# A gather by one-hot matmuls: in every other quad a second row unit is spread by the tensor engine

**Profile.** The page is one execution under the profiler, slowest core; times in us unless marked ns, Lnnn a source line. Parts: engine busy times, 40 slices in busy tenths (PEclk is TensorE's granted clock), DMA queues, the critical chain, the costliest instruction groups (busy, mean ns, idle before and its releaser), DMA issues. The chain is left out here.

```text
span 4683.9 us, 75502 instructions
## 1 busy us (share of the span) xinstructions
PE 3856.3 (82%) x26950; PEld 1947.8 (42%) x26998; DVE 3287.2 (70%) x4277; ACT 1860.6 (40%) x3203; POOL 1704.8 (36%) x2099
## 2 busy tenths in 40 slices
PE   2888877888659997499995999999998669858976
PEld 2433433334158775377774233223332423332322
DVE  7687887787767676666663688778877558636854
ACT  1322222222025443100000688778877257516730
POOL 0122222222244235211210566656655346425620
PEclk6898989898659998699997899999999879987987
DMA  0000000000065456323334999999996599579922
GB/s 29 10 27 28 18 18 28 18 27 19 18 207 172 157 178 207 100 96 113 102 101 109 230 244 245 227 236 223 241 232 167 158 216 242 103 122 230 243 93 99
DMA packets 343951, 624.12 MB, mean 133 GB/s; under 512 B 177996, under 2 KB 230028, under 8 KB 337444
## 3 DMA queue, kind: packets, MB, share of 16 engines
q1 hardware_dynamic: 318868, 547.22, 44.3%
q10 hardware_dynamic: 12432, 38.55, 4.5%
q0 software_dynamic: 12288, 33.57, 2.2%
HBM read 463.71 MB, written 155.45 MB: 132 GB/s over the span
## 5 line engine op out<-in xcount | busy, mean ns | idle before, releaser
L2068 POOL TENSOR_SCALAR g_kw<-g_kw 128x512 f32<-128x512 f32 x1536 | 956.9, 647 | 708.1 <-ACT g_kw L2050 631.0
L2050 ACT ACTIVATE g_vw<-ps,l_index 128x512 f32<-128x512 f32 x1536 | 968.6, 684 | 303.6 <-PE ps L2110 303.3
L2087 DVE SCALAR_TENSOR_TENSOR g_prod<-g_vw,ps 128x1024 f32<-128x1024 f32 x768 | 903.1, 1217 | 246.0 <-PE ps L2125 245.7
L2110 PE MATMUL ps<-g_coord,l_spread 80*128 80x512 f32 x1920 | 683.6, 455 | 123.6 <-DMA g_coord<-coords 123.2
L2110 PEld LDWEIGHTS ps<-g_coord,l_spread 80*128 80x128 f32 x1920 | 315.9, 196 | 823.8 <-ACT g_vw L2050 639.8
L1926 PE MATMUL ps<-o_planes,o_w 128*128 128x512 f32 x2304 | 571.9, 410 | 30.0 <-DVE o_planes L1826 16.3
L2125 PE MATMUL ps<-g_kw,g_img 32*32 32x512 f32 x12288 | 470.2, 630 | 77.6 <-DVE g_prod L2087 41.2
L1926 PEld LDWEIGHTS ps<-o_planes,o_w 128*128 128x128 f32 x2304 | 442.0, 193 | 153.8 <-issue 16.3
L2076 DVE TENSOR_SCALAR g_kw<-g_rows,l_index 128x1536 f32<-128x1536 f32 x384 | 390.9, 1018 | 150.3 <-DMA g_rows<-whole 150.2
L2135 PE MATMUL ps<-g_prod,l_fold 128*32 128x512 f32 x3072 | 425.0, 624 | 5.7 <-DVE g_prod L2087 4.7
L750 PE MATMUL ps<-l_rows_p,l_sel 72*128 72x512 bf16 x768 | 275.1, 446 | 177.5 <-DVE l_seen L617 87.1
(11 more groups left out here) (312 smaller groups left out, 4943.4 us busy)
## 6 DMA issues: line engine op xcount, KB each, us to landing
g_rows<-whole SPq DMA_DIRECT2D x1536, 192.0 KB, 11.9
coords<-o_parts SPq DMA_DIRECT2D x32, 1024.0 KB, 3.9
l_x<-xcur SPq DMA_DIRECT2D x24, 1024.0 KB, 7.0
g_coord<-coords ACTq DMA_DIRECT2D x84, 256.0 KB
l_token<-taken SPq DMA_DIRECT2D x149, 128.0 KB
given<-l_y SPq DMA_DIRECT2D x149, 128.0 KB
coords<-o_parts SPq DMA_DIRECT2D x32, 512.0 KB, 5.6
gathered<-g_res SPq DMA_DIRECT2D x48, 256.0 KB, 20.9
```

What stands on the lines that cost most here:

```text
L2050: nc.scalar.activation(to, bank(a % RING), ACT.Relu, bias=index[:, 0:1]).then_inc(sem("ring_read"), 1)
L2068: nc.gpsimd.tensor_scalar(part, part, 1.0, 0.0, ALU.min, ALU.max).then_inc(sem("clamped"), 1)
L2087: nc.vector.scalar_tensor_tensor(prod[:, n % PB, 2 * half:2 * half + 2, :].rearrange("p r n -> p (r n)"), vw[:, n % VB, 2 * half:2 * half ...
L2110: nc.tensor.matmul(bank(a % RING), spread[:, h, c if kind == "v" else 4, :], coord[:, s % 2, t, j * HALF:(j + 1) * HALF], start=True, stop ...
```

**Old kernel.**

| | before |
|---|---|
| median of 3 runs | 4689.03 us (4680.58 to 4708.97) |
| the profiled execution's own time | 4685.84 us |
| its span | 4683.9 us |
| mean granted clock of TensorE | 0.887 |
| PE busy | 3856.3 us (82%) |
| DVE busy | 3287.2 us (70%) |
| ACT busy | 1860.6 us (40%) |
| POOL busy | 1704.8 us (36%) |
| DMA moved | 624.12 MB, mean 133 GB/s |

**Task.**

```python
def _deform(x, ow, ob):
    B, C, H, W = x.shape
    off = _conv(x, ow, 1) + ob[None, :, None, None]
    off = off.reshape(B, C, 2, H, W)
    ...
    py = jnp.clip(yy + off[:, :, 0], 0.0, H - 1)
    px = jnp.clip(xx + off[:, :, 1], 0.0, W - 1)
    y0 = jnp.floor(py).astype(jnp.int32)
    x0 = jnp.floor(px).astype(jnp.int32)
    ...
    return v00 * (1 - wy) * (1 - wx) + v01 * (1 - wy) * wx + v10 * wy * (1 - wx) + v11 * wy * wx
h = _deform(x, ow1, ob1)
h = _bn(_conv(h, w1, 0), g1, b1, m1, v1)
h = _deform(h, ow2, ob2)
h = _bn(_conv(h, w2, 1), g2, b2, m2, v2)
h = _deform(h, ow3, ob3)
h = _bn(_conv(h, w3, 0), g3, b3, m3, v3)
return jax.nn.relu(h)
```

**Patch.** In quads with an odd group number, row unit 1 is spread by TensorE and emptied by ScalarE, as unit 0 already is, and DMA sends two channels in place of three (`spread_units` gives 2 there, 1 elsewhere). The new spread is the last of its turn. `coord` gets eight more partitions (88) for the coordinates of those channels, with four more loads per set, and the 0/1 matrix a sixth column block. VectorE's instruction in these quads covers 1024 elements per partition in place of 1536. ScalarE has one more instruction there. The number of image matmuls, clamps and folds stays.

```diff
@@ -30,7 +30,8 @@
 NG = BLK // 4
 UNITS = P // BLK
 QUADS = P // (UNITS * 4)
-CROWS = 80
+CROWS = 88
+PAIRED = 80
 LAST_IMGS = 4
 PASS = 4
 GN_EPS = 1e-5
@@ -1955,10 +1956,14 @@
         RING, FOLD_BANK, ROW_BANK = 3, 3, 4
         ring, at = [], {}
 
+        def spread_units(q):
+
+            return 1 + quads[q][2] % 2
+
         def turn_tasks(n):
 
-            order = [("v", n + 1, 0), ("v", n + 1, 1), ("v", n + 1, 2), ("k", n + 2, 0), ("v", n + 1, 3)]
-            return [t for t in order if 0 <= t[1] < Q]
+            order = [("v", n + 1, 0), ("v", n + 1, 1), ("v", n + 1, 2), ("k", n + 2, 0), ("v", n + 1, 3), ("k", n + 2, 1)]
+            return [t for t in order if 0 <= t[1] < Q and (t[0] == "v" or t[2] < spread_units(t[1]))]
 
         for n in range(-2, Q):
             for task in turn_tasks(n):
@@ -1978,9 +1983,10 @@
               .then_inc(sem(f"coord_loaded{s % 2}"), 16)
 
         def load_rows(queue, wait, s, t):
-            queue.dma_start(coord[CM:CROWS, s % 2, t].bitcast(F32),
-                         coords[s, 0].rearrange("(r t q) s n -> t r q s n", r=4, t=4)[t, :, 0:2]
-                         .rearrange("r q s n -> r (q s) n")).then_inc(sem(f"coord_loaded{s % 2}"), 16)
+            units = coords[s, 0].rearrange("(r t q) s n -> t r q s n", r=4, t=4)[t]
+            third = channel_of(1, 1)
+            for part, of in ((coord[CM:PAIRED, s % 2, t], units[:, 0:2]), (coord[PAIRED:CROWS, s % 2, t], units[:, third:third + 1])):
+                queue.dma_start(part.bitcast(F32), of.rearrange("r q s n -> r (q s) n")).then_inc(sem(f"coord_loaded{s % 2}"), 16)
 
         def load_part(queue, wait, s, i):
             if i < 4:
@@ -1999,10 +2005,11 @@
                     if q >= SB:
                         sp.wait_ge(sem("sent_relu"), q - SB + 1)
                     t, h = divmod(g, 2)
+                    first = spread_units(q)
                     for r in (0, 2, 1, 3):
-                        lo = r * SIDE + 8 * t + channel_of(h, 1)
-                        sp.dma_start(rows[r * SIDE:(r + 1) * SIDE, q % SB].rearrange("p c n -> p (c n)"),
-                                     whole[s, j, lo:lo + 3].rearrange("q n -> (q n)").partition_broadcast(SIDE))\
+                        lo = r * SIDE + 8 * t + channel_of(h, first)
+                        sp.dma_start(rows[r * SIDE:(r + 1) * SIDE, q % SB, 0:4 - first].rearrange("p c n -> p (c n)"),
+                                     whole[s, j, lo:lo + 4 - first].rearrange("q n -> (q n)").partition_broadcast(SIDE))\
                           .then_inc(sem(f"rows_sent{q % SB}"), 16)
 
                 def store(r):
@@ -2060,8 +2067,8 @@
             def _(pool):
                 for q in range(Q):
                     for c in range(4):
-                        if c == 0:
-                            pool.wait_ge(sem("ring_read"), at["k", q, 0] + 1)
+                        if c < spread_units(q):
+                            pool.wait_ge(sem("ring_read"), at["k", q, c] + 1)
                         else:
                             pool.wait_ge(sem("sent_relu"), q + 1)
                         part = kw[:, q % KB, c, :]
@@ -2073,8 +2080,9 @@
                     dve.wait_ge(sem(f"rows_sent{q % SB}"), 64 * (q // SB + 1))
                     if q >= KB:
                         dve.wait_ge(sem("rows_summed"), q - KB + 1)
-                    nc.vector.tensor_scalar(kw[:, q % KB, 1:4, :].rearrange("p c n -> p (c n)"),
-                                            rows[:, q % SB].rearrange("p c n -> p (c n)"), index[:, 0:1], 0.0, ALU.add,
+                    first = spread_units(q)
+                    nc.vector.tensor_scalar(kw[:, q % KB, first:4, :].rearrange("p c n -> p (c n)"),
+                                            rows[:, q % SB, 0:4 - first].rearrange("p c n -> p (c n)"), index[:, 0:1], 0.0, ALU.add,
                                             ALU.max).then_inc(sem("sent_relu"), 1)
 
                 def weigh(n, half):
@@ -2106,8 +2114,8 @@
                     if a >= RING:
                         pe.wait_ge(sem("ring_read"), a - RING + 1)
                     if j == 0 and g == 0:
-                        pe.wait_ge(sem(f"coord_loaded{s % 2}"), 128 * (s // 2 + 1))
-                    nc.tensor.matmul(bank(a % RING), spread[:, h, c if kind == "v" else 4, :],
+                        pe.wait_ge(sem(f"coord_loaded{s % 2}"), 192 * (s // 2 + 1))
+                    nc.tensor.matmul(bank(a % RING), spread[:, h, c if kind == "v" else 4 + c, :],
                                      coord[:, s % 2, t, j * HALF:(j + 1) * HALF], start=True,
                                      stop=True).then_inc(sem("ring_filled"), 1)
 
@@ -2190,7 +2198,7 @@
 
     sem = st.sem
     c = {
-        "spread": st.sb("spread", [CROWS, 2, 5, P], F32R), "fold": st.sb("fold", [P, QUADS, BLK]),
+        "spread": st.sb("spread", [CROWS, 2, 6, P], F32R), "fold": st.sb("fold", [P, QUADS, BLK]),
         "index": st.sb("index", [P, 1]),
         "w2": st.sb("w2", [P, KC, CM]), "w3": st.sb("w3", [P, 6, CM]), "w4": st.sb("w4", [CM, C]),
         "grid": st.sb("grid", [P, N]), "wide": st.sb("wide", [P, KC, C]), "average": st.sb("average", [P, P]),
@@ -2559,18 +2567,21 @@
     route = np.concatenate([(first_row + np.arange(E)[None, :] * room).ravel(), np.arange(max(MOST)) * P, number.ravel(),
                             (first_row + E * room + spare).ravel(),
                             (np.arange(E * (PT + 1)) % (PT + 1) > 0).ravel()]).astype(np.float32)
-    cols = np.zeros((UNITS, 8, 2, 2, 5, P), np.float32)
-    rows = np.zeros((UNITS, 2, 2, 2, 5, P), np.float32)
+    cols = np.zeros((UNITS, 8, 2, 2, 6, P), np.float32)
+    rows = np.zeros((UNITS, 2, 2, 2, 6, P), np.float32)
+    third = np.zeros((UNITS, 2, 2, 6, P), np.float32)
     fold = np.zeros((P, QUADS, BLK), np.float32)
     for h in range(2):
         for q in range(4):
             mine = slice(q * SIDE, (q + 1) * SIDE)
             rows[q, h, :, h, 4, mine] = 1
+            if h:
+                third[q, :, h, 5, mine] = 1
             for n in range(4):
                 cols[n, channel_of(h, q), :, h, n, mine] = 1
             for t in range(QUADS // 2):
                 fold[mine, 2 * t + h, 8 * t + channel_of(h, q)] = 1
-    spread = np.concatenate([cols.reshape(CM, 2, 5, P), rows.reshape(16, 2, 5, P)])
+    spread = np.concatenate([v.reshape(-1, 2, 6, P) for v in (cols, rows, third)])
     return {
         "route": route, "part": p.astype(np.float32).reshape(P, 1), "above": (p[:, None] < p[None, :]).astype(np.float32),
         "index": np.arange(E, dtype=np.float32), "side": np.arange(SIDE, dtype=np.float32),
```

More of the change, by code:

```diff
@@ L2204, in load_constants @@
     with ExitStack() as own:
-        spread_f = own.enter_context(nc.sbuf_tensor("spread_f", [CROWS, 2, 5, P], F32))
+        spread_f = own.enter_context(nc.sbuf_tensor("spread_f", [CROWS, 2, 6, P], F32))
         ow_f = {n: own.enter_context(nc.sbuf_tensor(f"ow_f{n}", [P, 6, P], F32)) for n in (2, 3)}
```

**Forecast.** The prediction took TensorE and DMA both to be at their limit. Added spread matmuls at 58 us less 70 us of regained waits gave -12 us, so 4677 us, range 4635 to 4722 us.

**After the run.** Change in run time: -0.45%.

| | before | after |
|---|---|---|
| median of 20 runs each | 4691.89 us (4669.21 to 4721.88) | 4670.59 us (4661.76 to 4679.51) |
| profiled execution's own time | 4685.84 us | 4665.84 us |
| its span | 4683.9 us | 4664.2 us |
| mean granted clock of TensorE | 0.887 | 0.899 |

The ratio is 0.9955, with a 95% interval of 0.9939 to 0.9971: 21 us faster, within 1%.

The account below looks back on a forecast made before the run.

Parts of the forecast that it names:

- The waits for rows go, 70 us: In the gathers, fewer sent bytes remove most waits: 46 of 54 us in the first, 24 us in the two short ones.
- TensorE works without a gap, so an added spread costs 0.30 us, 58 us in all: In an undisturbed gather turn of 3.82 us TensorE is the limit, so 192 added spreads cost 0.30 us each, 58 us.
- DMA is at its limit too: In the gather's gapless stretch the DMA engines are full, 1.00; where DMA falls behind, VectorE waits and the loop slips.
- The added spread's bank comes free in time: In a turn's tail, the bank frees with ScalarE's third read, ending at 2768.13, about when the added matmul would start.
- ScalarE's sixth read fits into its idle time: In turns with the added spread, ScalarE's sixth read of 0.61 us fits its 0.65 us idle before the head.
- GpSimd's clamps stay off the path: In the gather turn, GpSimd's clamps end later, but still about 0.5 us ahead of the row units.
- VectorE's shorter cut is worth nothing: In the changed quads VectorE gets shorter, which gains nothing where TensorE is the limit.
- The far larger case that the prediction feared, a delay of 0.6 us: The added spread waits for its bank, delaying row units 0.6 us, not 0.3: 115 us cost against 70, 4734 us.

**Why the time came within the forecast, and which of its steps did not hold.**

The main cause of the measured 21 us is the traffic. With a sixth of the sent row bytes cut alone, nothing added and VectorE's instructions as long as before, the kernel took 4599.20 us against 4682.69 us: 83.5 us faster. The rest of the change gave back most of it. With the same traffic and 192 added matmuls on TensorE it took 4623.19 us, the whole change with the coordinate loads issued at most two to a turn took 4631.19 us, and the change as it is takes 0.9955 of the time before, 21 us less.

In what follows a turn is one quad's round, 3.82 us where nothing disturbs it. Its head is three spread matmuls, its tail two, or three where the change adds one (a paired turn).

- **The waits for rows go, 70 us.** The prediction took 54 us lost in the first gather (4.04 us a quad against 3.82), 46 of it to be regained, and half as much for the others. The mechanism was right: the 17 waits inside the first gather are gone, and DMA's share fell from 1.00 and 0.98 to 0.84 and 0.90 in the two stretches compared. The size was 83.5 us, give or take 15, by the times, and 66 us by the gathers of the two traces, so 70 is not contradicted.
- **TensorE works without a gap, so an added spread costs 0.30 us, 58 us in all.** This step failed. A turn of 3.82 us was set by a loop: 16 image matmuls (1.15 us), VectorE's two weighings of what they wrote (2.35 us), and back, since the next row units write the same banks; with two gaps of about 0.15 us it closes. TensorE fitted into it with 0.2 us to spare. The added matmul alone cost 24.0 us by the times, give or take 13, and about 13 us by the turns of the traces (7.70 us for two, 7.63 without it). Shortening VectorE's second weighing from 1024 to 768 elements, with TensorE's work unchanged, saved 60.9 us. PE's 97.20 of 100 us was no proof of a limit, since matmuls are pipelined and their ends are modelled: with the shorter weighing PE showed 100.00 at a turn of 3.62 us. The Trainium skill says in "Perfetto Trace Analysis", section "Identifying the Most-Contended Engine", that the matmuls' busy share is a poor measure of how near TensorE is to its limit, because pipelined matmuls look smaller in a trace. This case agrees that it is a poor measure, with 97.20 and 0.2 us of slack in 3.82, but here the share looked larger than the load.
- **DMA is at its limit too.** True where it mattered: its share was 1.00 to 1.02 in the undisturbed stretches, and a sixth fewer row bytes took the waits away.
- **The added spread's bank comes free in time.** Nearly, not quite. Its weights waited 0.26 us for the read by ScalarE that frees the bank, and three tail spreads took 1.05 us, where they took 0.96 with the added matmul written into the bank of the one before it. Two successive turns took 7.77 us, against 7.70 with that matmul alone: 0.07 us in each of 192 paired turns, some 14 us. The far larger case that the prediction feared, a delay of 0.6 us, did not come.
- **ScalarE's sixth read fits into its idle time.** Right for the read itself: its wait before the head's read fell from 0.65 to 0.2 us and TensorE's head was not late. What the prediction left out is that ScalarE also issues the coordinate loads, and the change raises them from two to four in each of two turns per set. Two issues (0.66 and 0.64 us) had delayed nothing; four took 2.63 us (0.66 + 1.97), and the next read came 1.3 us late. These turns lasted 4.63 and 5.20 us, about 2.0 us above plain ones, 42 us over the 21 sets that are loaded so. Issuing the loads at most two to a turn brought 32 us back in time, give or take 16, and the gathers' sum fell by 42.6 us in the traces. The Trainium skill says in "DMA: Bandwidth & Descriptors", section "Issuing engines are not separate DMA queues", that using several engines to start DMAs saves only the sequencer's time of starting them, usually small beside the transfer. The trace agrees on the proportion: an image load on the same queue took 0.41 us to start and 8.9 us to land, in the median. Yet this small time, four in a row, held up the engine's own next read.
- **GpSimd's clamps stay off the path.** The traces agree: in an unpaired and a paired turn they ended 0.57 and 0.96 us ahead of the row units. Where the trace puts a wait of 0.5 us before the row units down to GpSimd, the wait ends with VectorE's weighing.
- **VectorE's shorter cut is worth nothing.** The traces agree, though no run takes it alone, and the reason given was not the right one. The cut lies after the weighings, outside the loop that sets the turn, and VectorE's idle time before the next weighing grew from 0.53 to 0.93 us. The loop through VectorE's weighings, and not TensorE, was the limit.

So errors offset each other, and that the time came so near the forecast is in part luck. The matmuls cost 34 to 45 us less than was forecast; some 32 to 42 us of load issues were not in the sum at all, nor were some 14 us for the bank. By the times, 8 us are left between the matmul alone and the whole change with spread-out loads (4631.19 - 4623.19), good to some 10. The wait for the bank accounts for them by the turns; no run takes it away alone.

**What to carry to other kernels.**

A turn that an engine seems to fill may be set by a loop through a buffer: follow the two engines that alternate on one set of banks, add their times, and compare with the turn, before charging new work at its full length. When loads are added, look at the engine that issues them: its issue time stands in its own instruction stream, and here two issues in a turn cost nothing where four cost 0.8 to 1.3 us. When a change makes a saving and a cost of the same size, run each alone, as the sum of the two hides errors in both.

**What was not expected of the hardware.**

- A DMA issue on ScalarE's queue took about 0.66 us for the row coordinates' loads of 8 and 16 partitions; the next read of a bank started 0.1 us after the last issue.
- The trace named VectorE (1.48 and 1.62 us) as what ScalarE's two late reads waited for, though its weighings had ended over 3 us before them, and GpSimd for a wait of the row units, though its clamps had ended 0.5 us before.
- The waits for rows cost more than themselves. In the kernel before, VectorE waited 4.31 us for rows at 2950.27, and TensorE's row units waited 3.89 us in turn. TensorE's granted clock then fell, to 0.70 from 2950 to 2960 us, a mean of its two levels (2.4 and 1.2 GHz), and the turn from 2955.68 to 2961.77 took 6.09 us with no wait for rows in it:

```profile
2950.27 1.02 DVE L2076 TENSOR_SCALAR g_kw<-g_rows,l_index 128x1536 f32<-128x1536 f32 x1 [4.31 <-DMA g_rows<-whole]
...
2955.68 2.35 DVE L2087 SCALAR_TENSOR_TENSOR g_prod<-g_vw,ps 128x1024 f32<-128x1024 f32 x2 [1.16 <-PE ps L2125]
...
2961.77 2.35 DVE L2087 SCALAR_TENSOR_TENSOR g_prod<-g_vw,ps 128x1024 f32<-128x1024 f32 x2 [2.81 <-PE ps L2125]
```

The clock was 0.97 in that stretch of 100 us, and 1.00 in every full window inside the first gather after the change. So a part of what the smaller traffic regained is clock; no run separates it.
